# A post-norm decoder layer on eight cores: every remainder on VectorE, the last residual as identity times z2, and cross attention with one maximum over 375 keys

**Trace summary.** How to read it: one execution, slowest core, us unless ns; L and a number is a source line. 1 busy time by engine, 2 the same in 40 slices (tenths; PEclk the granted TensorE clock), 3 DMA queues, 4 the chain that set the end, 5 groups by cost and what they waited for, 6 DMA issues and landing times.

```text
span 122.8 us, 1472 instructions; the slowest of 8 cores (116.1 to 122.8 us)
## 1 busy us (share of the span) xinstructions
PE 95.6 (78%) x507; PEld 71.8 (58%) x507; DVE 94.2 (77%) x127; ACT 66.9 (55%) x113; POOL 55.0 (45%) x36
## 2 busy tenths in 40 slices
PE   6489988999659822999946999999506999999800
PEld 6386756776337502687724787789405767865500
DVE  0024968899669998999999999997997579788160
ACT  4044749584198994019980799968026468320020
POOL 1000000069203699912569382999970089900010
PEclk9999999999999995589999999999975599999997
DMA  2989999999999999997970997940000000000004
GB/s 54 248 266 312 314 350 340 352 331 328 328 350 354 348 344 330 287 307 268 292 250 25 256 290 295 418 196 0 0 0 0 0 0 0 5 0 0 0 4 146
DMA packets 7446, 24.52 MB, mean 200 GB/s; under 512 B 976, under 2 KB 1456, under 8 KB 7440
## 3 DMA queue, kind: packets, MB, share of 16 engines
q1 hardware_dynamic: 7168, 24.14, 60.5%
q10 hardware_dynamic: 272, 0.30, 0.9%
HBM read 23.97 MB, written 0.46 MB: 199 GB/s over the span
## 4 chain that ended last, share of the span: by engine, by line
DVE 21%; DMA 20%; PE 19%; issue 15%; POOL 13%; ACT 7%; POOLq 0%; DVEq 0%; ACTq 0%
DMA w_raw<-w_all 15%; PE bank L298 6%; POOL w_raw L1046 6%; DVE ln L850 5%; DMA ident<-identity 5%; ACT w_hi L592 4%; DVE k_mix L772 4%; DVE w_lo L751 3%; POOL w_lo L1027 3%; PE bank L308 2%; PE bank L490 2%; PE bank L315 2%; DVE prob L796 2%; POOL b_lo L1027 2%; PE bank L375 2%
## 5 line engine op out<-in xcount | busy, mean ns | idle before, releaser
L1027 POOL TENSOR_TENSOR w_lo<-w_raw,w_hi 128x1024 fp32r<-128x1024 f32 x14 | 37.4, 2684 | 52.5 <-ACT w_hi L592 52.5
L592 ACT ACTIVATE w_hi<-w_raw 128x1024 fp32r<-128x1024 f32 x40 | 41.6, 1055 | 13.4 <-DMA w_raw<-w_all 10.2
L751 DVE TENSOR_TENSOR w_lo<-w_raw,w_hi 128x1024 fp32r<-128x1024 f32 x26 | 33.2, 1297 | 5.6 <-ACT w_hi L592 5.5
L298 PE MATMUL bank<-w_hi,xz_hi 128*112 128x512 f32 x48 | 20.5, 427 | 3.3 <-ACT w_hi L592 3.3
L298 PE MATMUL bank<-w_hi,xz_lo 128*112 128x512 f32 x48 | 19.9, 414 | 0.0
L308 PE MATMUL bank<-w_lo,xz_hi 128*112 128x512 f32 x48 | 15.2, 419 | 0.5 <-POOL w_lo L1027 0.3
L298 PEld LDWEIGHTS bank<-w_hi,xz_hi 128*112 128x112 f32 x48 | 9.0, 187 | 7.8 <-issue 5.3
L298 PEld LDWEIGHTS bank<-w_hi,xz_lo 128*112 128x112 f32 x48 | 9.0, 187 | 2.5
L610 ACT ACTIVATE prob<-prob,shift 112x112 f32<-112x112 f32 x16 | 6.0, 377 | 6.9 <-DVE shift L789 6.9
L308 PEld LDWEIGHTS bank<-w_lo,xz_hi 128*112 128x112 f32 x48 | 7.8, 180 | 3.0 <-POOL w_lo L1027 1.1
L751 DVE TENSOR_TENSOR xz_lo<-bank,xz_hi 128x448 fp32r<-128x448 f32 x4 | 2.5, 620 | 7.5 <-ACT xz_hi L592 7.5
(11 more groups left out here) (120 smaller groups left out, 188.2 us busy)
## 6 DMA issues: line engine op xcount, KB each, us to landing
w_raw<-w_all SPq DMA_DIRECT2D x40, 512.0 KB, 14.5
ct<-ctx_tok SPq DMA_DIRECT2D x3, 512.0 KB, 19.5
b_raw<-lora_b_bias SPq DMA_DIRECT2D x1, 512.0 KB, 8.0
x_in_sb<-x_tok SPq DMA_DIRECT2D x1, 448.0 KB, 5.5
a_raw<-lora_a SPq DMA_DIRECT2D x1, 256.0 KB, 7.5
out<-y SPq DMA_DIRECT2D x2, 112.0 KB, 2.5
out<-y ACTq DMA_DIRECT2D x1, 224.0 KB, 2.5
tables<-rotary_causal SPq DMA_DIRECT2D x1, 112.0 KB, 14.7
```

Of the source, the lines that this page charges most:

```text
L298: pe.matmul(ACC[g][0:S, :], a[:, k, :], w_hi[c % RING][:, kk, :], start=(k == 0 and a is hi), stop=False)
L592: return act.activation(to, frm, ACT.Copy)
L751: return dve.tensor_tensor(to, a, b.bitcast(F32), ALU.subtract)
L1027: return pool.tensor_tensor(to, a, b.bitcast(F32), ALU.subtract)
```

**Timings so far.**

- time, median of 3 runs: 123.11 us (122.35 to 123.33)
- profiled execution, slowest core: span 122.8 us (cores 116.1 to 122.8)
- busy: TensorE / VectorE / ScalarE / GpSimd: 95.6 / 94.2 / 66.9 / 55.0 us
- weight traffic: 40 chunks of 512 KB; 24.5 MB in all
- 40 to 50 us: TensorE busy, VectorE busy, granted clock: 5.00, 9.43, 0.82
- 70 to 80 us: the same: 10.00, 9.93, 1.00
- 80 to 90 us: the same: 7.62, 9.15, 1.00
- 90 to 100 us: the same: 6.79, 7.14, 0.66
- 100 to 110 us: the same: 9.78, 8.79, 1.00

**Task.**

```python
# x (8, 112, 1024), ctx (8, 375, 1024), all float32
x = layernorm(x + self_attention(x, Wq, Wk, Wv, Wo))     # 16 heads, rotary, causal
a = einsum('bqd,bkd->bqk', x, ctx)                        # cross attention, no projections
x = layernorm(x + einsum('bqk,bkd->bqd', softmax(a), ctx))
y = einsum('bsd,od->bso', x, W) + bias                    # last layer
y += where(use_lora, (x @ A.T) @ B.T, 0)                  # rank 16, adapter chosen by batch index
out = layernorm(x + y)
```

**Modification.** VectorE makes all 40 weight remainders, the three of the context and the two low-rank ones; GpSimd keeps its three small powers and the fills at the start. The identity is no longer added onto the weight: two products of the identity with z2, in plain float32, open the two banks of the last layer. Cross attention puts all 375 keys into one bank of scores with one maximum and two exponentials (256 and 119 columns) that share it, and each half of the context product sums its three key tiles in one bank. The low-rank rounding of b, the routing and the statistics of z2 move later.

```diff
-REST_V = [0, 1, 2, 3, 4, 5, 6, 7, 8, 10, 12, 13, 14, 15, 17, 23, 27, 28, 29, 31, 34, 35, 36, 37, 38, 39]
-REST_P = [9, 11, 16, 18, 19, 20, 21, 22, 24, 25, 26, 30, 33, 32]
+HI_A = list(range(CHUNKS))
+REST_V = list(range(CHUNKS))
...
-        CSCORE, CP_TURN, MIX_TAIL = bank[4:6], bank[2:4], bank[4:6]
+        CSCORE, CP_TURN = bank[4], (bank[5], bank[7])
...
+            def cscore(ks, terms):
+
                 for k in ks:
                     for a, c in terms:
-                        last = pe.matmul(CSCORE[p][0:S, 0:cols.stop - cols.start], a[:, k, :], c[:, k, cols],
+                        last = pe.matmul(CSCORE[0:S, 0:LKE], a[:, k, :], c[:, k, 0:LKE],
                                          start=(k == 0 and a is xz_hi and c is cf_hi),
                                          stop=(k == KT - 1 and a is xz_lo))
                 return last
...
+            pe.wait_ge(cexped, 1)
+            turn_cp(0, (0, 1))
+            pe.wait_ge(cexped, 2)
+            pe.wait_ge(pad_set, 1)
+            turn_cp(1, (2,))
             pe.wait_ge(cp_rounded, 1)
-            pe.wait_ge(ct_rest_p, 2)
-            mix(0, 0, (0,), hi_terms)
+            pe.wait_ge(ct_rest_v, 2)
+            mix(0, (0, 1), hi_terms)
+            pe.wait_ge(cp_rest, 1)
+            mix(0, (0, 1), lo_terms)
             pe.wait_ge(cp_rounded, 2)
...
+            pe.wait_ge(ct_rest_v, CC)
+            mix(0, (2,), hi_terms)
             pe.wait_ge(cp_rest, 2)
...
+            mix(0, (2,), lo_terms).then_inc(mixed, 1)
+            mix(1, (0, 1, 2), hi_terms)
             turn_z(2, z2)
-            mix(1, 1, (2,), lo_terms).then_inc(mixed, 1)
+            mix(1, (0, 1, 2), lo_terms).then_inc(mixed, 1)
...
+            def add_residual(n):
+
+                pe.wait_ge(z_set, 3 + n)
+                pe.matmul(ACC[8 + n][0:S, :], ident[0:S, 0:S], z2[:, half(n)], start=True, stop=False)
...
+            add_residual(0)
             for k in range(GROUP):
                 pe.wait_ge(z_rounded, 3 + k // KK)
                 ffn(0, k, hz_hi, w_hi)
             turn_z(3, z2)
+            add_residual(1)
...
@@ vector: the order of the work @@
-            rest_w(10)
+            rest_w(9, 10)
             mask_and_top(0)
             mask_and_top(1)
-            rest_w(12, 13)
+            rest_w(11, 12, 13)
             normalise(0)
             rest_w(14, 15)
             mix_qk(2)
-            rest_w(17)
+            rest_w(16)
             mix_qk(3)
             rotate_qk(2)
             rotate_qk(3)
-            centre_ct(0)
+            rest_w(17, 18)
             mask_and_top(2)
             normalise(1)
             mask_and_top(3)
+            rest_w(19)
+            centre_ct(0)
             keep_prob_t(0)
             normalise(2)
+            rest_w(20)
+            normalise(3)
             centre_ct(1)
-            normalise(3)
-            rest_w(23)
+            rest_w(21, 22, 23)
             rest_cf(0)
             rest_heads(0)
             keep_prob_t(1)
+            rest_w(24)
             centre_ct(2)
             rest_cf(1)
             rest_heads(1)
-            rest_w(27, 28, 29)
+            rest_w(25, 26, 27, 28)
             add_attention(0)
             stat(0, z1, 0)
             rest_cf(2)
             rest_z(0, xz_hi, xz_lo)
-            rest_w(31)
-            rest_ct(2)
+            rest_w(29, 30, 31)
+            rest_ct(0)
             add_attention(1)
             stat(0, z1, 1)
             measure(0)
             rest_z(1, xz_hi, xz_lo)
             set_back(0)
-            choose()
-            cross_top(0)
+            rest_ct(1)
+            cross_top()
+            rest_ct(2)
+            rest_cp(0)
+            rest_cp(1)
+            cross_invert()
+            rest_w(32)
+            add_mix(0)
+            rest_w(33)
+            add_mix(1)
+            rest_z(2, hz_hi, hz_lo)
+            rest_z(3, hz_hi, hz_lo)
             rest_w(34)
-            cross_top(1)
-            rest_cp(0)
-            cross_below()
-            cross_invert()
-            rest_cp(1)
-            add_mix(0, 0)
-            add_mix(1, 0)
-            add_mix(0, 1)
-            add_mix(1, 1)
-            rest_z(2, hz_hi, hz_lo)
             stat(1, z2, 0)
             stat(1, z2, 1)
-            rest_z(3, hz_hi, hz_lo)
+            measure(1)
             rest_w(35)
-            measure(1)
+            choose()
+            rest_low(0)
+            keep_deviation()
+            rest_low(1)
             rest_w(36)
-            keep_deviation()
-            rest_w(37, 38)
             keep_low()
-            rest_w(39)
+            rest_w(37, 38, 39)
...
@@ gpsimd: the order of the work @@
-            rest_w(9, 11, 16, 18, 19, 20, 21, 22, 24, 25, 26, 30)
-            add_diag(32)
-            add_diag(33)
-            rest_ct(0)
             power(0)
-            rest_ct(1)
-            rest_w(33)
-            rest_low(0)
-            rest_w(32)
-            add_diag(38)
-            rest_low(1)
-            add_diag(39)
             power(1)
             power(2)
```

More of the change, by code:

```diff
@@ L29 @@
 LKE = LK + LK % 2
-PARTS = ((0, 2), (2, 1))
+FRONT = 2 * P
 R = 16
@@ L52 @@
 TOP = 229344
-HI_A = [0, 1, 2, 3, 4, 5, 6, 7, 8, 9, 10, 11, 12, 13, 14, 15, 16, 17, 18, 19, 20, 21, 22, 23, 24, 25, 26, 27,
-        28, 29, 30, 31, 34, 33, 32, 35, 37, 36, 38, 39]
-HI_V = []
-REST_V = [0, 1, 2, 3, 4, 5, 6, 7, 8, 10, 12, 13, 14, 15, 17, 23, 27, 28, 29, 31, 34, 35, 36, 37, 38, 39]
-REST_P = [9, 11, 16, 18, 19, 20, 21, 22, 24, 25, 26, 30, 33, 32]
[L63 to L67, removed]
+HI_A = list(range(CHUNKS))
+REST_V = list(range(CHUNKS))
 def build(nc, x_tok, w_all, ctx_tok, lora_a, lora_b_bias, starts, route, rotary_causal, identity, out):
@@ L139, in build @@
         minus_half = tile("minus_half", [S, 1])
-        ctop, cshift, cbelow, cweight, csum, cfactor = [
-            tile(n, [S, len(PARTS)]) for n in ("ctop", "cshift", "cbelow", "cweight", "csum", "cfactor")]
-        cleast, cwhole = tile("cleast", [S, 1]), tile("cwhole", [S, 1])
+        ctop, cshift, cwhole, cfactor = [tile(n, [S, 1]) for n in ("ctop", "cshift", "cwhole", "cfactor")]
+        csum = tile("csum", [S, 2])
         starts_i = tile("starts_i", [RANKS, NA + 1], I32)
@@ L175, in build @@
         x1_set, cexped, cp_rounded, low_rounded = sem("x1_set"), sem("cexped"), sem("cp_rounded"), sem("low_rounded")
-        cweighed = sem("cweighed")
-        x_rest, w_rounded_v, w_rest_v = sem("x_rest"), sem("w_rounded_v"), sem("w_rest_v")
+        x_rest, w_rest_v = sem("x_rest"), sem("w_rest_v")
         qk_mixed, qk_rotated = sem("qk_mixed"), sem("qk_rotated")
@@ L186, in build @@
         ctopped, cshifted, cinverted, cp_rest = sem("ctopped"), sem("cshifted"), sem("cinverted"), sem("cp_rest")
-        cleast_set, cbelow_set, z2_begun = sem("cleast_set"), sem("cbelow_set"), sem("z2_begun")
         routed, deviation_kept = sem("routed"), sem("deviation_kept")
@@ L190, in build @@
         warm_set, y_ready = sem("warm_set"), sem("y_ready")
-        pad_set, w_rest_p, diag_added = sem("pad_set"), sem("w_rest_p"), sem("diag_added")
-        ct_rest_p, low_rest, rstd_set = sem("ct_rest_p"), sem("low_rest"), sem("rstd_set")
+        pad_set, low_rest, rstd_set = sem("pad_set"), sem("low_rest"), sem("rstd_set")
         y_ready_a = sem("y_ready_a")
@@ L215, in wait_hi @@
         def wait_hi(engine, c):
[L217 to L220, removed]
+            engine.wait_ge(w_rounded_a, HI_A.index(c) + 1)
         def wait_rest(engine, c):
[L224 to L227, removed]
+            engine.wait_ge(w_rest_v, REST_V.index(c) + 1)
         def wait_consumed(engine, c):
@@ L240, in wait_whole @@
         def wait_whole(engine, c):
[L242 to L245, removed]
+            wait_raw(engine, c)
             if c >= RING:
@@ L464, in _ @@
             low(31)
-            def cscore(p, ks, terms):
-                cols = slice(P * PARTS[p][0], min(P * sum(PARTS[p]), LKE))
+            def cscore(ks, terms):
                 for k in ks:
                     for a, c in terms:
-                        last = pe.matmul(CSCORE[p][0:S, 0:cols.stop - cols.start], a[:, k, :], c[:, k, cols],
+                        last = pe.matmul(CSCORE[0:S, 0:LKE], a[:, k, :], c[:, k, 0:LKE],
                                          start=(k == 0 and a is xz_hi and c is cf_hi),
@@ L474, in cscore, with turn_cp, mix @@
                 return last
[L476 to L482, removed]
+            def turn_cp(p, tiles):
+                for i, c in enumerate(tiles):
                     last = pe.transpose(CP_TURN[p][:, i * S:i * S + S], cprob[:, c * P:c * P + P], ident[0:S, 0:S])
                 last.then_inc(cp_turned, 1)
-            def mix(p, n, tiles, terms):
+            def mix(n, tiles, terms):
                 for c in tiles:
                     for a, w in terms:
-                        last = pe.matmul((MIX, MIX_TAIL)[p][n][0:S, :], a[:, c, :], w[c][:, half(n)],
```

(141 more changed lines are left out.)

**Estimate beforehand.** Weights from HBM bound the slowest core to about 36 us, then VectorE's time up to cross attention; cross attention's gain is given back in the last layer. 123.1 + 1, or + 3 with the slow clock, taken as 124.3 us, range 119.5 to 127.5.

**After the run.** Run time went up by 7.4%.

| | before | after |
|---|---|---|
| time, median, measured beside each other | 123.22 us (122.35 to 123.40) | 132.15 us (131.78 to 132.72) |
| ratio | | 1.0739, 95% interval 1.0639 to 1.0839 |
| profiled execution, slowest core | 122.8 us (core 2) | 130.7 us (core 6) |
| busy: TensorE / VectorE / ScalarE / GpSimd | 95.6 / 94.2 / 66.9 / 55.0 us | 102.1 / 91.9 / 67.2 / 3.0 us |

A forecast was written before the change was run, and what follows sets the result against it.

The forecast's parts named there:

- the slow clock of TensorE in the last layer: Last layer: TensorE's new idle stretch of 4 to 5 us could halve its clock, adding up to 2 us.
- What GpSimd cost VectorE: Whole kernel: some 18 us of VectorE's busy time is standing behind GpSimd; work taken over costs about 21, merging saves about 2.
- Arrival at cross attention within 1 us of before: Up to cross attention: VectorE's sum is nearly unchanged, so arrival stays within 1 us of before.
- Cross attention shorter by 6 to 7 us: Cross attention: 5.7 us of standing goes, one product of 375 keys saves about 1 us; last layer starts 6 to 7 earlier.
- The last layer gives it back: Last layer: TensorE awaits some 7 us of VectorE work, then 1.5 us more for a remainder behind the low-rank result.
- The residual products, plain float32: Last layer: two plain float32 products of 512 columns take 0.86 us each, one of them on the path.
- The other side, 119 us if the last layer does not starve: VectorE reaches cross attention 3 us earlier and the last layer does not starve: 119 us; chance of faster 0.25.

**Why the prediction was wrong.**

The forecast was 124.3 us, within 119.5 to 127.5, from 123.1 before the change. The kernel took 132.15 us against 123.22. The step that failed is the slow clock of TensorE in the last layer: the forecast took it as a possible extra of up to 2 us and left it all but out of its central figure, and it cost 5.1 us. A second term was too large: cross attention was to give 6 to 7 us and gave 4.9 on the slowest core.

The main cause of the loss is the order of VectorE's program in the last layer. It holds back two remainders that TensorE awaits, for 4.4 and 1.6 us, and TensorE's clock falls to half behind each wait. With the low-rank remainders made earlier, where VectorE waits for the context product anyway, and the remainder of chunk 37 (one of the last weight's chunks) made ahead of the low-rank result, and no work taken from VectorE, the kernel took 121.36 us, ratio 0.9822 to the kernel before (0.9718 to 0.9926). The first move alone gave 125.12 us (122.50 to 125.79), the second alone 126.96 (126.50 to 129.01).

The forecast beside the slowest cores of the two profiles, as changes against before (us):

| term | forecast | measured |
|---|---|---|
| arrival at cross attention | 0, within 1 | +0.1 |
| cross attention | -6 to -7 | -4.9 |
| last layer, waits and residual products | about +7.5 | +7.3 |
| last layer and its end, slow clock | 0 to +2 | +5.1 |
| span | +1, or +3 | +7.9 |

The rest, 0.3 us, is spread over the last layer. Point by point:

**What GpSimd cost VectorE: right in kind, some 3 us small.** The forecast took some 18 us of VectorE's busy time for standing, and about 21 us as the price of the work it takes over, 2 us of which the merged halves save. VectorE's busy time went from 94.2 to 91.9 us, so by the same prices the standing was about 21 us. k_mix fell from 1,498 to 422 ns and a 112x1 operation in cross attention from 5.85 to 0.16 us. That operation had stood behind three subtractions of GpSimd (2.37, 2.33 and 1.25 us), not two as the forecast said. With twelve remainders given back to GpSimd, k_mix took 1,498 ns again. The Trainium skill, "SBUF — State Buffer", section "Who interferes with whom", says that a VectorE instruction with two SBUF inputs contends with a GpSimd instruction that reads SBUF, and calls the pair of ports that the two engines share an exclusive lock. The trace agrees for k_mix and the probabilities, and a maximum of the same 448 columns, with one input, took 620 ns in both kernels. The weight remainders, which have two inputs too, hardly show it: 1,297 ns before and 1,218 after.

**Arrival at cross attention within 1 us of before: right for the slowest core, wrong for the median one.** The slowest started it at 82.2 us, before the change at 82.1; the median went from 77.0 to 80.7. In three traces in which GpSimd made the front's twelve remainders the median was 77.0, 78.8 and 79.0 us, in five in which VectorE made all of them 80.3 to 81.2. The forecast was read from the slowest core, whose weights had come late, which may be what hid this; no run tests it. It mattered less for the time, which goes by the slowest.

**Cross attention shorter by 6 to 7 us: the mechanism right, the size too large.** It went from 18.8 to 13.9 us on the slowest core, 18.9 to 13.9 on the median. The forecast counted 5.7 us of standing as gone and about 1 us for the single product over all keys; TensorE's wait only went from 5.6 to 1.5 us, which it still waits for the exponentials. Both slowest cores then ran part of the context product at half speed, so this cost nothing against before; but two cores of the kernel after kept the granted clock at 1.00 there and took 12.4 us, 6.5 less than the median before. So the forecast's 6 to 7 us would have needed the clock too, which it did not mention.

**The last layer gives it back: the waits right, the clock not.** The forecast named both waits, for the low-rank remainders and for the chunk behind the low-rank result. From its first to its last hi*hi product (those of two rounded operands) the last layer took 26.6 us on the slowest core against 14.5 before. Of these 12.1 us, 4.4 is the wait for the remainder of b (the second low-rank matrix), 1.6 that for chunk 37 (1.5 was forecast), 0.9 the second residual product and 0.4 the part of the first that reaches past the start counted here. Some 2.2 is the first fall of the clock (24 low-rank products 0.107 and not 0.058 us apart, and five others 0.43 and not 0.23), and 2.3 a second fall that I did not foresee (from the last products with b to the last hi*hi product 5.3 us and not 3.0). The low-rank product began at 105.8 us, 0.9 later than before and not 0.5 earlier, as the layer itself began less early. TensorE's wait there asks for both low-rank remainders, while the product reads only the first, done 1.3 us before; a wait for that one alone was not tried.

**The slow clock as a possible extra of up to 2 us: the step that failed.** The idle stretch of 4.4 us was in the sum, and before the change the clock had fallen in stretches of 4.6 and 5.6 us of idling; it was the likely case and belonged into the central time. And it came twice: on the slowest core the granted clock was 0.50 from 106 to 110 us and again from 118 to 122. Together the two falls cost 4.5 us up to the last hi*hi product and 0.6 in the products behind it. The runs tie both to the waits, the second not plainly: with the low-rank remainders made earlier both falls were gone, and with chunk 37's remainder made earlier the second was gone, on all eight cores; with both waits left and the first filled with twenty spare products of TensorE the first fall was gone and the second came on five cores, and the kernel took 131.74 us (129.43 to 134.40), too spread to price the clock by it.

**The residual products, plain float32: right.** In the chain that ended last one of them has 0.86 us, as 0.216 us for 128 columns had promised. The Trainium skill, "FP8 and Floating Point Precision", section "TensorE Precision Notes", says that true float32 goes through the array in four passes. Four times the 0.23 us between two rounded products of 512 columns is 0.92 us, an estimate by that page, near the measured 0.86. With both residual products still in place the reordered kernel was faster than before, and its last layer only 1.2 us longer, so they are not the cause.

**The other side, 119 us if the last layer does not starve:** near what the change could bring, though not by the way that was forecast, an arrival 3 us earlier. Without the starving the kernel took 121.36 us, and 119.80 with twelve remainders of the front left to GpSimd; on the slowest core of neither was cross attention reached 3 us earlier (83.0 and 81.3 us, against 82.1).

That the kernel would be slower was the likeliest of the three outcomes (0.47), but the central figure was only 1% above the time before.

**What to carry to other kernels.**

When work moves to an engine that runs its program in order, a sum of busy time says little: here VectorE was busy for 2.3 us less and the kernel lost 9 us. Write down, for each wait of the consumer, what stands ahead of the awaited result in the producer's program, and put that result into a gap where the producer waits anyway; never put work that the consumer needs soon behind a wait for the consumer itself. If the sum has a new idle stretch of TensorE as long as one that cost it its clock elsewhere in the same trace, put the slow clock into the central time, not into the range.

**What the runs showed of the hardware.**

A VectorE operation can stand behind several GpSimd instructions in a row, not only the one that is running: a 112x1 operation began at 85.33 us, 0.05 us after the first of three GpSimd subtractions without a pause, and ended at 91.18, when the last of them was done, 5.85 us for 0.16 us of work. It was 5.83 to 5.85 us on all eight cores. When GpSimd was made to wait for that operation, one of the next small ones of VectorE stood 2.37 us behind a single subtraction.

Whether TensorE's clock falls depends on more than the wait beside it. With both waits in the last layer (4.4 and 1.6 us) the clock fell to half a second time, late in the layer, on five of eight cores; with the 1.6 us wait alone, and with the 4.4 us wait alone, the last products ran at full speed on all eight; with the long gap filled by spare products and the short wait left, it fell again on five. In cross attention of the kernel after, a wait of 1.5 us was followed by half speed on six cores and not on the other two. What ties these together stays open.
